# Two layer norms from one set of statistics, six banks for the projection's tiles, the last unit's sums one tile in

## What was changed

Norm 2 and norm 3 take their items together: the list of stage 1 is now four items (3, g). Mean and variance of a group's four tiles are taken once, from `HT`; one deviation is the root of `var + eps`, and the other, of both norms in a row, is the root of `var * (1 + eps) + eps * eps`. `NT[1]` is written from `HT` with the second, and the once normed rows `Y` are written by GpSimd from `HT` with the first, tile by tile, after its work on the transposes of this stage. The projection's tiles go to six banks (0, 1, 4 to 7, at the end 2 and 3), so TensorE waits for the tile six before; the transposes use banks 4 to 7 and now wait for the tile that was there last. The matmuls for the sums of the last unit stand behind tile 0 and no longer behind tile 3.

```diff
@@ -173,6 +173,9 @@
 
             at = PA[:, 4 * S:6 * S] if stage == 0 else V1[:, :, :, :].rearrange("p b t d -> p (b t d)")
             return at[:, (2 * (g % 2) + c) * HALF:(2 * (g % 2) + c + 1) * HALF]
+
+        def proj_bank(t):
+            return PS[:, (0, 1, 4, 5, 6, 7, 0, 1, 4, 5, 6, 7, 0, 1, 2, 3)[t], 0:C]
 
         def xbank(stage, g, c):
             return PS[:, (4 if stage else 0) + 2 * (g % 2) + c, :]
@@ -259,6 +262,7 @@
         rec2_done = sem("rec2_done")
         scaled = sem("scaled")
         y_ready = sem("y_ready")
+        y_normed = sem("y_normed")
         w_split = sem("w_split")
         fc1_ready = sem("fc1_ready")
         fc1_used = sem("fc1_used")
@@ -277,13 +281,13 @@
 
 
 
-        LN = [(HT, HT, 1e-12), (HT, NT[0], 1e-5), (HT, Y, 1e-5), (Y, NT[1], 1e-5), (Y, NT[2], 1e-5)]
+        LN = [(HT, HT, 1e-12), (HT, NT[0], 1e-5), (HT, Y, 1e-5), (HT, NT[1], 1e-5), (Y, NT[2], 1e-5)]
         DOUBLE = [(0, 0), (0, 1), (1, 0), (0, 2), (1, 1), (0, 3), (1, 2), (1, 3)]
-        ITEMS = [[(j, g) for j, g in DOUBLE], [(2 + j, g) for j, g in DOUBLE], [(4, g) for g in range(4)]]
-        ITEM0 = [0, 8, 16]
+        ITEMS = [[(j, g) for j, g in DOUBLE], [(3, g) for g in range(4)], [(4, g) for g in range(4)]]
+        ITEM0 = [0, 8, 12]
         ITEM0X = [0, 4, 8]
 
-        TAKE = [{4: [0], 6: [1], 7: [2, 3]}, {4: [0], 6: [1], 7: [2, 3]}, {1: [0], 2: [1], 3: [2, 3]}]
+        TAKE = [{4: [0], 6: [1], 7: [2, 3]}, {1: [0], 2: [1], 3: [2, 3]}, {1: [0], 2: [1], 3: [2, 3]}]
 
         def wait_normed(eng, stage, j, g):
 
@@ -555,10 +559,14 @@
                         pool.wait_ge(psum_step, 7 * u + i - 1)
                         nc.gpsimd.tensor_tensor(psum_of(u), prob(g), psum_of(u), ALU.add).then_inc(psum_step, 1)
 
-            wait_normed(pool, 1, 2, 0)
             pool.wait_ge(psum_step, 7 * NU)
 
             x_work(1, 3)
+            pool.wait_ge(rs_ready, 12)
+            for t in range(TB):
+                nc.gpsimd.tensor_scalar(Y[:, t, :], HT[:, t, :], MV[:, 3, t, 0:1], RS[:, 2, t:t + 1], ALU.subtract, ALU.mult)\
+                    .then_inc(y_normed, 1)
+            pool.wait_ge(y_normed, TB)
             pool.wait_ge(tr_done, 8)
             nc.gpsimd.memset(V2[:, :, :, :, D2:V2W], 1.0).then_inc(consts, 1)
             pool.wait_ge(q2_high, 16 + TB)
@@ -617,7 +625,7 @@
                 def deviation(k):
                     j, g = ITEMS[stage][k]
                     act.wait_ge(var_ready, ITEM0[stage] + k + 1)
-                    sd = SD[:, j, 4 * g:4 * g + 4]
+                    sd = SD[:, 2:4, 4 * g:4 * g + 4] if j == 3 else SD[:, j, 4 * g:4 * g + 4]
                     nc.scalar.activation(sd, sd, ACT.Sqrt).then_inc(std_ready, 1)
                 deviation(0)
                 for k, (j, g) in enumerate(ITEMS[stage]):
@@ -823,7 +831,15 @@
                     for t in blocks:
                         note(nc.vector.bn_aggr(MV[:, j, t, :], STAT[:, j, t, :]))
                     dve.wait_ge(dve_step, cnt[0])
-                    nc.vector.tensor_scalar(SD[:, j, 4 * g:4 * g + 4], MV[:, j, 4 * g:4 * g + 4, 1], eps, None, ALU.add)\
+                    sd, var = SD[:, :, 4 * g:4 * g + 4], MV[:, j, 4 * g:4 * g + 4, 1]
+                    if j == 3:
+
+
+                        note(nc.vector.tensor_scalar(sd[:, 2], var, eps, None, ALU.add))
+                        nc.vector.tensor_scalar(sd[:, 3], var, 1.0 + eps, eps * eps, ALU.mult, ALU.add).then_inc(var_ready, 1)
+                        dve.wait_ge(dve_step, cnt[0])
+                        return
+                    nc.vector.tensor_scalar(sd[:, j], var, eps, None, ALU.add)\
                         .then_inc(var_ready, 1)
                 stats(0)
                 for k, (j, g) in enumerate(ITEMS[stage]):
@@ -831,7 +847,8 @@
                         stats(k + 1)
                     cols = slice(4 * g, 4 * g + 4)
                     dve.wait_ge(std_ready, ITEM0[stage] + k + 1)
-                    link(nc.vector.reciprocal(RS[:, j, cols], SD[:, j, cols]))
+                    of = slice(2, 4) if j == 3 else j
+                    link(nc.vector.reciprocal(RS[:, of, cols], SD[:, of, cols]))
                     nc.vector.scalar_tensor_tensor(out=NB[:, j, cols], in0=MV[:, j, cols, 0], scalar=-1.0, in1=RS[:, j, cols],
                                                    op0=ALU.mult, op1=ALU.mult).then_inc(rs_ready, 1)
                     normalise(j, g)
@@ -954,16 +971,13 @@
             outputs(NU - 2)
 
             def before1(j, g):
-                if (j, g) == (2, 1):
+                if (j, g) == (3, 1):
                     recip(NU - 1)
                     outputs(NU - 1)
-                if j == 2:
-                    for t in range(4 * g, 4 * g + 4):
-                        dve.wait_ge(proj_ready, t + 2)
-                        note_used(nc.vector.tensor_tensor(HT[:, t, :], PS[:, t % 2, 0:C], HT[:, t, :], ALU.add))
-                    dve.wait_ge(proj_used, used[0])
-                else:
-                    wait_normed(dve, 1, 2, g)
+                for t in range(4 * g, 4 * g + 4):
+                    dve.wait_ge(proj_ready, t + 2)
+                    note_used(nc.vector.tensor_tensor(HT[:, t, :], proj_bank(t), HT[:, t, :], ALU.add))
+                dve.wait_ge(proj_used, used[0])
 
             used = [0]
 
@@ -1272,16 +1286,20 @@
                 b, half, blk = t // KB, t % KB // 4, t % 4
                 if t % KB == 0:
                     pe.wait_ge(ot_done, 2 * (NU - 2 + 2 * b))
-                if t == 4:
+                if t == 1:
                     d_job(NU - 1)
-                if t >= 2:
-                    pe.wait_ge(proj_used, t - 1)
+                if t == 2:
+                    pe.wait_ge(exp1_done, KB * NU)
+                if t >= 6:
+                    pe.wait_ge(proj_used, t - 5)
+                if t == 14:
+                    pe.wait_ge(o_copied, NU)
+                    pe.wait_ge(rec_done, NU)
                 for p in range(PAIRS):
-                    mm = pe.matmul(PS[:, t % 2, 0:C], OT[:, b, p, half, P * blk:P * blk + P], WP1[:, half, p, :],
+                    mm = pe.matmul(proj_bank(t), OT[:, b, p, half, P * blk:P * blk + P], WP1[:, half, p, :],
                                    start=(p == 0), stop=(p == PAIRS - 1))
                 mm.then_inc(proj_ready, 1)
-            pe.wait_ge(exp1_done, KB * NU)
-            pe.wait_ge(o_copied, NU)
+            pe.wait_ge(proj_used, 12)
             for g in range(4):
                 transpose(1, g)
             pe.wait_ge(xt_low, 8)
```

## The computation

```python
def _layernorm(x, axis=-1, eps=1e-05):
    m = jnp.mean(x, axis=axis, keepdims=True)
    v = jnp.var(x, axis=axis, keepdims=True)
    return (x - m) / jnp.sqrt(v + eps)

h = _L0_tok_ref(x, mask, W3, W5, W7, gamma, beta)
h = h + _L0_attn_ref(_layernorm(h), qkv_w, qkv_b, proj_w, proj_b)
h = h + _L0_ffn_ref(_layernorm(h), ...)

def _L0_ffn_ref(x, ...):
    nl = _ln(x[:B2], n1l_g, n1l_b)        # a second norm, of the normed rows
    ns = _ln(x[B2:], n1s_g, n1s_b)
    ...                                   # attention 2, then x + attn_out
    nl2 = _ln(x[:B2], n2l_g, n2l_b)
    ...
```

## The kernel as it stood

| | |
|---|---|
| time, median of 3 runs | 1308.33 us (1308.15 to 1309.9) |
| the profiled execution, its own time | 1304.91 us |
| its span in the trace | 1303.1 us |
| TensorE busy | 1113.6 us (85%) |
| VectorE busy | 817.2 us (63%) |
| ScalarE busy | 647.5 us (50%) |
| GpSimd busy | 475.4 us (36%) |
| last step of the first attention's values (L1231) ends | 718.6 us after the span's start |
| first step of the second attention's queries (L1296) starts | 793.07 us |

### One profiled run, no edit

How to read it: one execution, slowest core, us unless ns; L and a number is a source line. 1 busy time by engine, 2 the same in 40 slices (tenths; PEclk the granted TensorE clock), 3 DMA queues, 4 the chain that set the end, 5 groups by cost and what they waited for, 6 DMA issues and landing times.

```text
span 1303.1 us, 14696 instructions
## 1 busy us (share of the span) xinstructions
PE 1113.6 (85%) x5484; PEld 617.7 (47%) x5484; DVE 817.2 (63%) x1246; ACT 647.5 (50%) x793; POOL 475.4 (36%) x224
## 2 busy tenths in 40 slices
PE   2557999999999999999999756798888888867998
PEld 2555554444444444544444654542222223226888
DVE  5655766766677677677764465578888887616000
ACT  2443555444545454454444134147878876835233
POOL 3121765766576576657668111040000000003300
PEclk9889999999999999999999887569999999977999
DMA  5933121211111211211110004701211111000000
GB/s 138 131 102 108 34 57 25 57 43 39 49 49 35 55 45 31 62 25 49 49 33 13 12 1 155 275 1 37 72 39 57 54 38 37 7 25 1 25 13 13
DMA packets 45314, 68.10 MB, mean 52 GB/s; under 512 B 11238, under 2 KB 32041, under 8 KB 45017
## 3 DMA queue, kind: packets, MB, share of 16 engines
q1 hardware_dynamic: 32700, 60.89, 17.5%
q10 hardware_dynamic: 12544, 6.29, 1.6%
HBM read 26.15 MB, written 20.45 MB: 36 GB/s over the span
## 4 chain that ended last, share of the span: by engine, by line
PE 69%; DVE 16%; ACT 5%; issue 5%; DMA 2%; SPq 2%; ACTq 0%; POOL 0%; DVEq 0%; POOLq 0%
PE PS L1231 13%; PE PS L1216 8%; PE PS L1182 7%; PE PS L1363 7%; PE PS L1317 6%; PE PS L1217 6%; DVE MC L1001 5%; PE PS L1157 5%; PE PS L1469 4%; PE PS L1432 3%; DVE STAT L821 2%; PE PS L1305 2%; PE PS L1280 2%; DVE BIG L925 1%; PE PS L1124 1%
## 5 line engine op out<-in xcount | busy, mean ns | idle before, releaser
L556 POOL TENSOR_TENSOR PA<-PA 128x1024 f32<-128x1024 f32 x144 | 344.5, 2393 | 53.9 <-ACT PA L695 47.3
L903 DVE TENSOR_REDUCE MC<-PS 128x1 f32<-128x1024 f32 x192 | 233.5, 1216 | 147.0 <-PE PS L1182 145.5
L695 ACT ACTIVATE PA<-PS 128x1024 f32<-128x1024 f32 x192 | 195.6, 1026 | 202.1 <-PE PS L1217 201.4
L1001 DVE TENSOR_REDUCE MC<-PS 128x1 f32<-128x512 f32 x384 | 239.9, 684 | 52.5 <-PE PS L1317 52.4
L748 ACT ACTIVATE PA<-PS 128x1024 f32<-128x1024 f32 x192 | 194.1, 1024 | 62.9 <-PE PS L1349 60.6
L1231 PE MATMUL PS<-PA,V 128*64 128x512 f32 x768 | 207.4, 617 | 17.9 <-ACT DRO L677 9.4
L1317 PE MATMUL PS<-QK 64*128 64x512 f32 x384 | 145.8, 491 | 35.5 <-DVE MC L1001 26.9
L1216 PE MATMUL PS<-QK 128*128 128x512 f32 x384 | 172.0, 448 | 0.0
L1217 PE MATMUL PS<-QK 128*128 128x512 f32 x384 | 152.7, 398 | 0.0
L519 POOL COPY BIG<-BIG 128x256 f32<-128x256 f32 x12 | 4.8, 402 | 403.7 <-ACT BIG L629 403.7
L1349 PE MATMUL PS<-QK 64*128 64x512 f32 x384 | 135.1, 467 | 18.3 <-ACT QK L728 15.6
(11 more groups left out here) (158 smaller groups left out, 1365.7 us busy)
## 6 DMA issues: line engine op xcount, KB each, us to landing
QK<-QK SPq DMA_DIRECT2D x48, 256.0 KB, 2.9
VD<-BIG ACTq DMA_DIRECT2D x16, 384.0 KB, 3.4
V<-VD SPq DMA_DIRECT2D x12, 512.0 KB, 3.9
DRO<-RQ SPq DMA_DIRECT2D x192, 32.0 KB, 1.8
QK<-QI SPq DMA_DIRECT2D x12, 512.0 KB, 3.7
QK<-KI SPq DMA_DIRECT2D x12, 512.0 KB, 4.7
KI<-PA SPq DMA_DIRECT2D x12, 384.0 KB, 7.5
QI<-QK SPq DMA_DIRECT2D x6, 384.0 KB, 6.9
```

The costliest lines, as they stand in the source:

```text
L556: nc.gpsimd.tensor_tensor(psum_of(u), prob(g), psum_of(u), ALU.add).then_inc(psum_step, 1)
L695: nc.scalar.activation(prob(g).rearrange("p (x n) -> p x n", x=2), slot(k), ACT.Exp, scale=D1 ** -0.5)\
L903: nc.vector.tensor_reduce(MC[:, u % 2, i:i + 1], B1, AX.XY, ALU.max, negate=True).then_inc(rowmax, 1)
L1001: nc.vector.tensor_reduce(MC2[:, n % 2, i, e, hh:hh + 1], PS[:, (2 * w + e) % 3, :], AX.X, ALU.max)\
```

## Expected

The prediction took one chain, TensorE's projection tiles taking turns with VectorE's adds and norms, as the bound. 10 us in the tiles plus 4 us behind them, less 3.5 us of GpSimd waits, left 10.5 us: 1298 us, range 1293.5 to 1303.

## On the chip

The edit saved 1.1% of the run time.

The kernel takes 1293.53 us, median of 4 runs (1291.97 to 1296.92), where the kernel before took 1308.95 us (median of 4). By the medians that is 15.4 us less; the ratio is 0.9886 with a 95% interval of 0.9867 to 0.9905, which is 12.4 to 17.4 us. The profiled execution took 1293.29 us, with a span of 1291.4 us.

The account below looks back on a forecast made before the run.

Parts of the forecast that it names:

- The stops of TensorE: Projection tiles behind the last unit's outputs: eight left, none waiting for a norm, ending near 757.5 instead of 767.3, 10 us earlier.
- a slow start: Start of the eight projection tiles behind the outputs: about 1 us on top of 8 x 2.09, 17 to 18 us together.
- The outputs ahead of tile 8: Last unit's outputs: about 1 us later, as the reciprocal stands behind tile 3, which runs behind the sums; tiles start near 740.
- The work behind the last tile: Last tile to the weights' split, 20.8 us before: two sets of statistics go, each about 1.8 us plus waiting, 4 us saved.
- GpSimd against VectorE: VectorE's split of the weights: 16 new GpSimd passes, about 0.6 us each, fall on it and cost 3.5 us of waits.
- The sum: Whole kernel: 14 us gained, 3.5 us of waits against it, leaving 10.5 us; 1298 us, range 1293.5 to 1303.
- The rival in which every operation of the split waits some 1.7 us: Weights' split: longer GpSimd passes eat the 14 us, later outputs add to it: 1311 us; slower had 0.03.

## Review

### Why the time fell, and where the prediction was right or wrong

**The main cause.** The kernel became 15.4 us faster (12.4 to 17.4), and 13.3 us of it lie in the stretch between the first projection step and the first query step of the second attention, 74.50 us before and 61.21 us after. In that stretch VectorE made two rounds of statistics and norms for each group. With only two banks to run ahead in, this kept TensorE waiting for adds, in two stops of 2.62 and 1.98 us; and with two banks only six tiles were made ahead of the last unit's outputs, where it is now eight. Two of the rounds stood behind the last tile as well. Either part of the change ends the stops, and the shared statistics shorten what stands behind the last tile. The six banks alone took the stretch to 63.03 us. The shared statistics alone, with two banks and the first group's transposes taken one item later, took it to 62.47 us, which is 12.0 of the 13.3 us, and in the times that kernel (a ratio of 0.9893, 0.9844 to 0.9942) isn't told apart from the whole change (0.9886). The two parts together, with the last unit's sums left where they were, took it to 57.17 us. The gains of 11.5 and 12.0 us don't add up, since both remove the same stops: together they are 17.3 us. The third part, the sums behind tile 0, costs 1.5 us by the reciprocal that starts later (1.48 and 1.49 us in two pairs of traces). The other 2.6 us between 57.17 and 61.21 us are a lower TensorE clock, which is not shown to belong to the sums' place.

**The stops of TensorE: right, with a slow start that was too short.** The prediction had the projection's tiles run on without a stop and end 10 us earlier, counted from the first projection step. They ended 48.70 us behind it before and 39.74 us after, 9.0 us earlier. The outputs ahead of tile 8 were forecast about 1 us later, and the reciprocal that leads to them started 1.07 us later (10.70 us behind the first projection step before, 11.77 us after). Eight tiles were forecast in 17 to 18 us, about 1 us of it for a slow start. They took 18.44 us, with the granted clock at half for the first 4 us, where the same tiles took 15.87 us at the full clock, in the kernel with the last unit's sums left behind tile 3: the slow start was 2.6 us.

**The work behind the last tile: the number right, in part by luck.** It was forecast 4 us shorter, two sets of statistics of 1.8 us with a wait. It went from 20.89 to 16.62 us, 4.3 us, and with the shared statistics undone it was 20.89 us again, so the saving is theirs. But two sizes offset each other. In the trace of the kernel before, the two sets that go start at 772.73 and 775.88 us, 3.15 us apart, as the root and the write of the normed rows stand in the same chain; and with the shared statistics alone the work behind the last tile took 14.33 us, 6.6 us less than before. The whole change gives 2.3 us of that back. There VectorE waits 5.5 us for the first group's transposes before it adds the last four tiles, and in the kernel with the shared statistics alone, which takes these transposes one item later, 0.5 us. The banks and the sums' place don't move this part when the statistics stay as they are (20.89 and 20.88 us with whole norms, 16.62 and 16.63 us with shared ones), so this order is what is left as the cause, but no kernel changed it alone.

**GpSimd against VectorE: the term that was mis-sized.** The prediction took off 3.5 us for GpSimd's 16 new passes, which fall on VectorE's split of the weights. The cost was nothing: the split took 4.91 us before, 4.85 us after, and 4.90 us with the passes left out. Two things were wrong in it. The passes were put at 0.6 us by scaling from one of 1152 columns and take 1.0 us undisturbed, and only two of them, at 778.93 and 780.15 us, touch the split at all. And where they meet, the pass waits: the first took 1.23 us and the second 2.26 us where an undisturbed one takes 1.00, while VectorE's pair of operations beside it took 1.19 us against 1.04. The price of 3.5 us was drawn from one place, where a GpSimd subtraction of 1.26 us stood beside a four-column operation of VectorE, and that subtraction does hold VectorE up, as it did before the change (a conversion of 192 columns took 1.09 us beside it, 0.27 us alone). The Trainium skill, page "SBUF — State Buffer", section "SBUF: two separate sides", says that the two engines share a pair of ports and that, where VectorE's operation is in a two-port mode, or has two inputs in SBUF while GpSimd's reads SBUF, whoever starts first has the pair for its whole instruction. The subtraction in the kernel before agrees with it: it started at 781.07 us, and the four-column operation, which has two inputs there, started at 781.11 us and ended 0.02 us behind it. The passes, by their starts in the trace, do not. The second started at 780.15 us, and two operations of VectorE with two inputs in SBUF that started behind it, at 780.58 and 780.85 us, took 0.36 and 0.84 us, as without the passes (0.36 and 0.86 us):

```profile
780.15 2.26 POOL L567 TENSOR_SCALAR BIG<-HT,MV,RS 128x192 f32<-128x192 f32 x1
780.58 0.36 DVE L997 TENSOR_TENSOR QK<-BIG,QK 128x192 fp32r<-128x192 f32 x1
```

**The sum.** The prediction's gains of 14 us were 13.3 us in the trace. With 3.5 us taken off for GpSimd it said 10.5 us and 1298 us, with 1293.5 us as the lower bound. 1293.53 us was measured, and the four runs (1291.97 to 1296.92 us) lie on both sides of that bound, so that it falls just inside is luck. The 2 us by which the times exceed the stretch are within what the rest of the kernel differs from one trace to the next (1224.3 to 1234.1 us for the part outside the stretch), and no cause is claimed for them. The rival in which every operation of the split waits some 1.7 us was priced at 1311 us; its own terms give less, since eight such waits are 13.6 us against gains of 14 us, which leaves the time about where it was, even with the outputs' 1 us on top.

**Which part gives what: left out.** The prediction placed 10 us in the tiles and 4 us behind them, and did not say what each part of the change would give without the other. With the shared statistics undone the tiles still ended 8.8 us earlier, and nothing changed behind them; in this order the division held. With the shared statistics alone, in two banks, the tiles ended 5.4 us earlier as well, and TensorE was busy for all of the 22.57 us of the ten tiles behind the outputs. The two savings in the tiles overlap. And the sums' new place was counted as a delay of 1 us within that gain; it is a part with a cost of its own, as TensorE there waits 0.65 us for GpSimd and then does the sums ahead of tiles 1 to 3, whose statistics stand ahead of the reciprocal.

**What stays open.** Why TensorE's clock fell ahead of tile 8 in three kernels with the sums behind tile 0 (3.8 to 4.0 us without work), less in one with the sums behind tile 3 (3.05 us), and not in another (3.18 us). One trace of each doesn't tell whether the 2.6 us belong to the sums' place. What six banks and shared statistics give when the first group's transposes are taken one item later was not run. In the times the kernel with the sums behind tile 3 (a ratio of 0.9881, 0.9848 to 0.9914) isn't told apart from the whole change.

### What to carry to other kernels

When one engine waits for another in a stop-and-go chain, more buffers and less work for the slower engine remove the same stops: price each alone and both together, and don't add them up. Price contention by the very operation that will run, since one form may hold the other engine up and another form yield to it, as the subtraction and the passes did here; and don't scale a short operation's time down from a long one's. In a chain that ends in a long wait for outside (here the reciprocal and its way through memory), look at what is moved ahead of its start. And check each term of a sum by itself: two sizes that are off can offset each other, as behind the last tile here.

### What the hardware showed that was not expected

GpSimd's tensor_scalar with two scalars per row took 1.00 to 1.01 us for 192 columns when undisturbed (the median was 1.008 us), and that with one scalar 3.20 us for 1152 columns; a line through both has 0.57 us that don't depend on the columns, an estimate as if the two forms ran at one rate.

TensorE's granted clock fell to half (1.2 of 2.4 GHz) after standing still for 2.62 us ahead of tile 10 in the kernel before, and after 3.05 us with the six banks alone, but not after 3.18 us in the change with the sums behind tile 3, nor after 1.98 us ahead of tile 14 in the kernel before. The first of these cases, the pause and then a stretch shortly behind it (length, TensorE, weight loads, granted clock, DMA):

```profile
748.75:751.37 2.62, 0.00 (x1) 0.00 (x0) 1.00 0.01 3
...
753.50:755.50 2.00, 2.00 (x8) 2.00 (x7) 0.50 0.00 0
```

The Trainium skill, page "TensorE: Matmul & The Clock Gate", section "What's actually happening", has the clock set by how busy TensorE has been recently; the two levels are those of the traces, and the order of these four cases shows that the length of a pause alone doesn't tell the level behind it.
